# Attention inner loop of a transformer layer on eight cores: both query halves in one pass, with 1024-wide exponentials

## The chip, the cores and the metric

The kernel runs on all 8 cores of one Trainium2 chip (two dies of four cores). The metric is the device time of the slowest core in microseconds. Each core handles half of the 2048 positions of one of the four sequences (1024 query tokens) and computes keys and values for the whole sequence itself, so the cores don't exchange data.

## The reference

One layer: attention with rotary positions and a residual layer norm, then a mixture of experts and a second layer norm. What matters here is the attention.

```python
q, k, v = proj(Wq, bq), proj(Wk, bk), proj(Wv, bv)      # 16 heads of 128
q, k = _apply_rotary(q, cos, sin), _apply_rotary(k, cos, sin)
attn = jnp.einsum('bhqd,bhkd->bhqk', q, k) * scale
attn = jax.nn.softmax(attn, axis=-1)
out = jnp.einsum('bhqk,bhkd->bhqd', attn, v)
x = _layernorm(x + out_projection(out))
x = _layernorm(x + experts(x))                           # 8 experts, top 2
```

## The kernel before

Every engine's instructions are written out in one program order; a small scheduler (`Sched`) adds a semaphore wait wherever an operation reads or writes a named buffer that another engine touched. Within an engine the written order is the order of execution. PSUM is used as eight banks `pa0` to `pa7` of 128x512 f32, and `scr_bf` is a bf16 scratch of four 128x512 slots, named `sb0` to `sb3`.

Attention is `emit_group(gi)`, run for eight groups of two heads. A group does:

1. The V projection of both heads (L308, 256 matmuls of 256 columns into `pa4` and `pa5` in turn, each result copied out by ScalarE at L315, 16 blocks of 16 matmuls; group 0 has another form that runs while x arrives).
2. For each head (`hl` 0 and 1), the Q projection (`proj_rope(2, ...)`, 32 matmuls at L377 and L383 into `pa0` and `pa1`), the K projection (two rounds of 32 matmuls, K1 into `pa6` and `pa7`, K2 into `pa0` and `pa1`), each followed by evacuation on ScalarE (L354), squares (L359), a column sum on TensorE (L363) and its maximum on VectorE (L367), and the rotary step (L330, L335, L340, L345). At the end of K a bound on the scores is made (L410 to L430), which the exponentials use as their bias.
3. The attention of that head over 16 key chunks (`kc`) of 128. It goes through them twice, once for each half of 512 queries: `st_stage(0)`, then `st_stage(1)`. For each chunk it issues the scores matmul (`st_mm`, L440, into one of the four banks `pa4`, `pa5`, `pa0`, `pa1` in turn), the exponential on ScalarE (`st_exp`, L447, 128x512 out of PSUM into one of four slots), and two chunks behind it the row sum (`st_sum`, L453, into `pa7`) and the product with V (`st_pv`, L459, into `pa6`).
4. `epilogue(qb)` normalises one half: the reciprocal of one row of sums on VectorE (L493, 1x512), a matmul that spreads that row over 128 partitions (L495, into `pa3`), its copy (L498), the multiplication (L500), and the bias on ScalarE (L504). `epilogue(0)` stands inside `st_stage(1)`, ahead of the first sum of chunk 0; `epilogue(1)` stands at the end of the head. So the matmul L495 stands in TensorE's order ahead of the next work both times.

```python
st_stage(0)
st_stage(1, epi_hook=lambda: epilogue(0))
epilogue(1)
```

After the eight groups come the output projection (L544), the first layer norm, the router, the experts (L781, L798, L855) and the second layer norm.

Of the kernel before, what the change touches and what calls it, by code (L numbers as in the profile page):

```python
# [5 lines left out]
F32 = mybir.dt.float32  # L6
# [117 lines left out]
def build_program(debug=False):  # L124
# [72 lines left out]
    ew_sb = nc.alloc_sbuf_tensor("ew_sb", [128, 64], F32)  # L197
    m1_sb = nc.alloc_sbuf_tensor("m1_sb", [128, 8], F32)

    pa = [nc.alloc_psum_tensor(f"pa{i}", [128, 512], F32) for i in range(8)]  # L200

    S_ = Sched()
    S_.batch_sems.update({"cst", "gld", "st", "dbg", "dbg5"})
# [58 lines left out]
    def emit_group(gi):  # L262
# [56 lines left out]
        for hl in range(2):  # L319
# [114 lines left out]
                      "bkc", ck_sb, sk_sb, kbuf, koff,  # L434
                      [f"kb{hl}_{i}" for i in range(4)], finale=bound_finale)

            STB = (4, 5, 0, 1)

            def st_mm(t, kc, bank, qb, qoff=qoff, koff=koff):
                return t.matmul(  # L440
                    pa[bank].ap(),
                    kbuf.ap()[:, koff + kc * 128: koff + kc * 128 + 128],
                    qbuf.ap()[:, qoff + qb * 512: qoff + qb * 512 + 512],
                    start=True, stop=True)

            def st_exp(s, bank, slot):
                return s.activation(  # L447
                    scr_bf.ap()[:, slot * 512:(slot + 1) * 512],
                    pa[bank].ap(), AF.Exp, bias=mq_sb.ap()[:, 6:7],
                    scale=SCALE)  # L450

            def st_sum(t, kc, slot):
                return t.matmul(pa[7].ap(), ones_sq.ap(),  # L453
                                scr_bf.ap()[:, slot * 512:(slot + 1) * 512],
                                start=(kc == 0), stop=(kc == NDC - 1),
                                skip_group_check=True)

            def st_pv(t, kc, slot, hl=hl):
                return t.matmul(pa[6].ap(),  # L459
                                vbuf.ap()[:, kc * 256 + hl * 128:  # L460
                                          kc * 256 + hl * 128 + 128],
                                scr_bf.ap()[:, slot * 512:(slot + 1) * 512],
                                start=(kc == 0), stop=(kc == NDC - 1),
                                skip_group_check=True)

            def st_stage(qb, epi_hook=None):
                for kc in range(NDC):
                    bank = STB[kc % 4]
                    slot = kc % 4
                    T(lambda t, kc=kc, bank=bank, qb=qb, f=st_mm:  # L470
                      f(t, kc, bank, qb),
                      r=[f"kb{hl}_{kc // 4}", f"qb{hl}_{qb}"],
                      w=[f"pa{bank}"])
                    A(lambda s, bank=bank, slot=slot, f=st_exp: f(s, bank, slot),
                      r=[f"pa{bank}", "mq"], w=[f"sb{slot}"])
                    if kc == 2 and epi_hook is not None:
                        epi_hook()
                    if kc >= 2:
                        pkc = kc - 2
                        pslot = pkc % 4  # L480
                        T(lambda t, kc=pkc, slot=pslot, f=st_sum: f(t, kc, slot),
                          r=[f"sb{pslot}", "ones"], w=["pa7"])
                        T(lambda t, kc=pkc, slot=pslot, f=st_pv: f(t, kc, slot),
                          r=[f"sb{pslot}", f"vb{pkc}"], w=["pa6"])
                for pkc in (NDC - 2, NDC - 1):
                    pslot = pkc % 4
                    T(lambda t, kc=pkc, slot=pslot, f=st_sum: f(t, kc, slot),
                      r=[f"sb{pslot}", "ones"], w=["pa7"])
                    T(lambda t, kc=pkc, slot=pslot, f=st_pv: f(t, kc, slot),
                      r=[f"sb{pslot}", f"vb{pkc}"], w=["pa6"])  # L490

            def epilogue(qb):
                V(lambda v: v.reciprocal(rinv.ap(), pa[7].ap()[0:1, 0:512]),  # L493
                  r=["pa7"], w=["rinv"])
                T(lambda t: t.matmul(pa[3].ap(), ones_r_bf.ap()[0:1, 0:128],  # L495
                                     rinv.ap(), start=True, stop=True),
                  r=["rinv", "ones"], w=["pa3"])
                V(lambda v: v.tensor_copy(scr_f.ap()[:, 0:512], pa[3].ap()),  # L498
                  r=["pa3"], w=["sf0"])
                V(lambda v, hh=hh, qb=qb: v.tensor_tensor(  # L500
                    aog.ap()[:, hh * TL + qb * 512: hh * TL + qb * 512 + 512],
                    pa[6].ap(), scr_f.ap()[:, 0:512], ALU.mult),
                    r=["pa6", "sf0"], w=[f"ao{hh}"])
                A(lambda s, hh=hh, qb=qb: s.activation(  # L504
                    aog.ap()[:, hh * TL + qb * 512: hh * TL + qb * 512 + 512],
                    aog.ap()[:, hh * TL + qb * 512: hh * TL + qb * 512 + 512],
                    AF.Identity, bias=bvc.ap()[:, hh:hh + 1]),
                    r=[f"ao{hh}", "bvc"], w=[f"ao{hh}"])

            st_stage(0)  # L510
            st_stage(1, epi_hook=lambda: epilogue(0))
            epilogue(1)

    for gi in range(NH // 2):
        emit_group(gi)
# [493 lines left out]
```

How the kernel before makes its waits and increments, by code:

```python
    def replay(self, engname, engobj):  # L103
        wm = {}
        for o in self.stream[engname]:
            waits = {}
            for d in o["deps"]:
                if d["cnt"] is None:
                    continue
                val = (self.totals[d["sem"]]
                       if (d["dma"] and d["dma"] in self.batch_sems)
                       else d["cnt"])
                if waits.get(d["sem"], 0) < val:
                    waits[d["sem"]] = val
            wl = [(k, v) for k, v in waits.items() if wm.get(k, 0) < v]
            for k, v in wl:
                engobj.wait_ge(self.handles[k], v)
                wm[k] = v
            inst = o["fn"](engobj)
            if o["marked"]:
                inst.then_inc(self.handles[o["sem"]], 16 if o["dma"] else 1)
# [796 lines left out]
        @block.sync  # L918
        def _(s):
            S_.replay("sync", s)
            s.wait_ge(handles[("dma", "st")], st_total)
```

## Time and profile before

| | us |
|---|---|
| median of 2 runs | 3422.33 |
| lowest and highest of them | 3278.08 and 3566.58 |
| the profiled execution | 3279.23 |
| its span (slowest core) | 3277.5 |
| the spans of its eight cores | 3266.9 to 3277.5 |
| mean granted TensorE clock of the slowest core | 0.905 |

The profile is of the slowest core of one execution. Times in the rows are microseconds from the start of the span; PE is TensorE's matmuls, PEld its weight loads, DVE VectorE, ACT ScalarE. The granted clock (PEclk) is a share of 2.4 GHz: 1.00 is 2.4 GHz and 0.50 is 1.2 GHz. Matmuls are pipelined, so their starts give the pace, and a matmul's duration (0.38) is longer than the distance to the next one. The profiled execution agrees with the lower of the two runs.

### The profile page before, as it was taken

Reading aid. Unit: us, or ns where it says so; the run is one execution under the profiler, and the core shown is the slowest. Engines: PE = TensorE matmul, PEld = TensorE weight load, DVE = VectorE, ACT = ScalarE, POOL = GpSimd, SP = SyncE. Lnnn points to the kernel's source line nnn. Section 1 sums busy time; section 2 is a strip of 40 time slices with the busy share of each in tenths; the row PEclk is TensorE's granted clock in tenths of the full one; section 3 lists DMA queues with packets and bytes.
Section 4 is the critical chain, followed back from the end, with each engine's and each line's share of the span. In section 5 each row is a group of like instructions: output and inputs, shape, how many; then the busy total and the mean of one; then the engine's idle time right before and its main releaser. Section 6 shows DMA issues by size and latency. Waiting matters only on the chain.

```text
span 3277.5 us, 33185 instructions; the slowest of 8 cores (3266.9 to 3277.5 us)
## 1 busy us (share of the span) xinstructions
PE 2685.4 (82%) x12294; PEld 1227.7 (37%) x12294; DVE 893.7 (27%) x1428; ACT 711.6 (22%) x1116; POOL 170.4 (5%) x323
## 2 busy tenths in 40 slices
PE   4678787867777787777976999999999999898993
PEld 3225242423424252432422434343444434343441
DVE  0232323133232313233245131212222221312126
ACT  0433424343342433443210000000000000000021
POOL 1000000000000000000000010101010000101000
PEclk9878898888879898887977999999999999999996
DMA  8210100101010100000331444444443445444423
GB/s 149 33 26 14 26 14 14 22 5 25 13 26 14 26 14 13 14 7 7 65 58 30 78 62 76 71 71 71 66 74 63 77 61 79 63 71 68 68 46 115
DMA packets 50733, 155.38 MB, mean 47 GB/s; under 512 B 6162, under 2 KB 6290, under 8 KB 49298
## 3 DMA queue, kind: packets, MB, share of 16 engines
q0 software_dynamic: 47264, 142.69, 27.0%
q1 hardware_dynamic: 3314, 10.59, 0.9%
q8 instruction: 102, 1.67, 0.2%
q14 instruction: 53, 0.43, 0.0%
HBM read 287.54 MB, written 8.39 MB: 90 GB/s over the span
## 4 chain that ended last, share of the span: by engine, by line
PE 73%; DVE 10%; DMA 8%; issue 5%; ACT 3%; DVEq 0%; ACTq 0%; POOL 0%; POOLq 0%
PE pa L781 14%; PE pa L798 13%; PE pa L855 8%; PE pa L308 7%; DMA wslab<-w_t 6%; PE pa L377 6%; PE pa L383 6%; PE pa L453 4%; PE pa L440 4%; PE pa L459 4%; PE pa L544 3%; DVE rinv L493 3%; DMA R_bf<-x_t 2%; DVE vbuf L629 1%; PE pa L363 1%
## 5 line engine op out<-in xcount | busy, mean ns | idle before, releaser
L855 PE MATMUL pa<-aog,wslab 128*128 128x512 bf16 x2048 | 460.2, 380 | 56.4 <-DMA wslab<-w_t 55.8
L781 PE MATMUL pa<-xy,wslab 128*128 128x512 bf16 x2048 | 469.0, 389 | 0.0
L798 PE MATMUL pa<-xy,wslab 128*128 128x512 bf16 x2048 | 452.5, 379 | 0.0
L792 ACT ACTIVATE scr_bf<-pa 128x512 bf16<-128x512 f32 x128 | 69.5, 595 | 1326.8 <-PE pa L781 1326.8
L447 ACT ACTIVATE scr_bf<-pa,mq_sb 128x512 bf16<-128x512 f32 x512 | 332.5, 687 | 77.1 <-PE pa L440 75.3
L377 PE MATMUL pa<-R_bf,wslab 128*128 128x512 bf16 x768 | 314.0, 409 | 6.3 <-DMA wslab<-wq_t 6.3
L855 PEld LDWEIGHTS pa<-aog,wslab 128*128 128x128 bf16 x2048 | 194.3, 98 | 319.0 <-issue 99.1
L383 PE MATMUL pa<-R_bf,wslab 128*128 128x512 bf16 x768 | 312.0, 406 | 0.0
L781 PEld LDWEIGHTS pa<-xy,wslab 128*128 128x128 bf16 x2048 | 203.5, 100 | 254.9 <-issue 24.8
L798 PEld LDWEIGHTS pa<-xy,wslab 128*128 128x128 bf16 x2048 | 200.4, 98 | 241.6
L868 DVE TENSOR_TENSOR R_f<-pa,R_f 128x512 f32<-128x512 f32 x256 | 177.1, 692 | 342.3 <-PE pa L855 328.3
L813 DVE TENSOR_TENSOR scr_bf<-pa,scr_f 128x512 bf16<-128x512 f32 x128 | 87.9, 687 | 651.3 <-PE pa L798 651.3
L453 PE MATMUL pa<-scr_bf,ones_sq 128*128 128x512 bf16 x512 | 218.9, 428 | 24.7 <-ACT scr_bf L447 23.0
L459 PE MATMUL pa<-scr_bf,vbuf 128*128 128x512 bf16 x512 | 218.7, 427 | 21.4 <-DVE aog L500 21.4
L440 PE MATMUL pa<-qbuf,kbuf 128*128 128x512 bf16 x512 | 218.5, 450 | 0.0
L367 DVE TENSOR_REDUCE msc<-pa 1x1 f32<-1x512 f32 x96 | 65.1, 678 | 552.4 <-PE pa L363 552.4
L308 PE MATMUL pa<-wslab,R_bf 128*128 128x256 bf16 x1792 | 214.2, 286 | 0.0
L493 DVE RECIPROCAL rinv<-pa 1x512 bf16<-1x512 f32 x32 | 107.1, 3346 | 365.6 <-PE pa L453 365.6
L308 PEld LDWEIGHTS pa<-wslab,R_bf 128*128 128x128 bf16 x1792 | 183.0, 102 | 32.3 <-issue 3.1
L363 PE MATMUL pa<-scr_bf,ones_sq 128*128 128x512 bf16 x96 | 40.5, 422 | 161.7 <-ACT scr_bf L359 129.2
L377 PEld LDWEIGHTS pa<-R_bf,wslab 128*128 128x128 bf16 x768 | 80.0, 104 | 112.6 <-issue 37.3
L383 PEld LDWEIGHTS pa<-R_bf,wslab 128*128 128x128 bf16 x768 | 79.5, 104 | 102.9 <-issue 24.6
(120 smaller groups left out, 1581.0 us busy)
## 6 DMA issues: line engine op xcount, KB each, us to landing
wslab<-w_t POOLq DMA_DIRECT2D x128, 512.0 KB, 5.3
wslab<-w_t POOLq DMA_DIRECT2D x128, 256.0 KB, 3.8
wslab<-wv_t POOLq DMA_DIRECT2D x8, 1024.0 KB, 8.9
R_bf<-x_t POOLq DMA_DIRECT2D x16, 512.0 KB, 7.3
wslab<-wq_t POOLq DMA_DIRECT2D x8, 1024.0 KB, 9.0
wslab<-wk_t POOLq DMA_DIRECT2D x8, 1024.0 KB, 9.0
wslab<-wo_t POOLq DMA_DIRECT2D x16, 512.0 KB, 5.1
y<-R_f SPq DMA_DIRECT2D x16, 512.0 KB, 2.7
```

What stands on the lines that cost most here:

```text
L308: last = t.matmul(pa[bank].ap()[:, 0:256], R1_bf.ap()[:, dc * S + tc * 128: dc * S + tc * 128 + 128], wslab.ap()[:, 8192 + dc * 256: 8192 ...
L377: t.matmul(pa[pb[0]].ap(), wslab.ap()[:, wbase + dc * 128: wbase + dc * 128 + 128], R1_bf.ap()[:, dc * S + a * 512: dc * S + a * 512 + 512 ...
L383: return t.matmul(pa[pb[1]].ap(), wslab.ap()[:, wbase + dc * 128: wbase + dc * 128 + 128], R1_bf.ap()[:, dc * S + a * 512 + 512: dc * S + ...
L440: return t.matmul(pa[bank].ap(), kbuf.ap()[:, koff + kc * 128: koff + kc * 128 + 128], qbuf.ap()[:, qoff + qb * 512: qoff + qb * 512 + 512 ...
L447: return s.activation(scr_bf.ap()[:, slot * 512:(slot + 1) * 512], pa[bank].ap(), AF.Exp, bias=mq_sb.ap()[:, 6:7], scale=SCALE)
L453: return t.matmul(pa[7].ap(), ones_sq.ap(), scr_bf.ap()[:, slot * 512:(slot + 1) * 512], start=(kc == 0), stop=(kc == NDC - 1), skip_group ...
L459: return t.matmul(pa[6].ap(), vbuf.ap()[:, kc * 256 + hl * 128: kc * 256 + hl * 128 + 128], scr_bf.ap()[:, slot * 512:(slot + 1) * 512], s ...
L493: V(lambda v: v.reciprocal(rinv.ap(), pa[7].ap()[0:1, 0:512]), r=["pa7"], w=["rinv"])
L781: last = t.matmul(pa[nc2].ap(), wslab.ap()[:, W1OFF[s1] + dc * 128: W1OFF[s1] + dc * 128 + 128], xy.ap()[:, dc * TL + nc2 * 512: dc * TL + ...
L798: last = t.matmul(pa[4 + nc2].ap(), wslab.ap()[:, W3OFF[s1] + dc * 128: W3OFF[s1] + dc * 128 + 128], xy.ap()[:, dc * TL + nc2 * 512: dc * ...
L855: last = t.matmul(pa[wb + nc2].ap(), wslab.ap()[:, W2OFF[s2] + fc * 128: W2OFF[s2] + fc * 128 + 128], aog.ap()[:, fc * TL + nc2 * 512: fc ...
L868: V(lambda v, hc=hc, nc2=nc2, wb=wb: v.tensor_tensor(R1_f32.ap()[:, hc * TL + nc2 * 512: hc * TL + nc2 * 512 + 512], pa[wb + nc2].ap(), R1 ...
```

## The change

The two passes over the key chunks become one. For each chunk the scores of both query halves are made (two matmuls at L471 with the same keys), into two neighbouring banks which are now one tensor of 128x1024 (`pb0` holds what was `pa0` and `pa1`, `pb1` is `pa2` and `pa3`). One exponential (L478) covers both, 128x1024, from `pb[j]` into half of `scr_bf`, with j the parity of the chunk. The sums and V products (L450, L457, two of each) come one chunk behind instead of two; sums accumulate in `pa6` and `pa7`, products in `pa4` and `pa5`. So the scores are double buffered in pairs of banks where there were four single banks.

The epilogue comes once for each head, at its end: for each half a reciprocal of the whole 128x512 tile of sums on VectorE (L490; the sums are made with a matrix of ones, so all 128 partitions hold them), the multiplication (L493) and the bias (L497). The spreading matmul and its copy are gone.

```diff
-    pa = [nc.alloc_psum_tensor(f"pa{i}", [128, 512], F32) for i in range(8)]
+    pb = [nc.alloc_psum_tensor(f"pb{i}", [128, 1024], F32) for i in range(4)]
...
+    pa = [_PA(pb[i // 2], (i % 2) * 512) for i in range(8)]
...
-            def epilogue(qb):
-                V(lambda v: v.reciprocal(rinv.ap(), pa[7].ap()[0:1, 0:512]),
-                  r=["pa7"], w=["rinv"])
-                T(lambda t: t.matmul(pa[3].ap(), ones_r_bf.ap()[0:1, 0:128],
-                                     rinv.ap(), start=True, stop=True),
-                  r=["rinv", "ones"], w=["pa3"])
-                V(lambda v: v.tensor_copy(scr_f.ap()[:, 0:512], pa[3].ap()),
-                  r=["pa3"], w=["sf0"])
...
-            st_stage(0)
-            st_stage(1, epi_hook=lambda: epilogue(0))
-            epilogue(1)
...
+                    for qb in range(2):
+                        T(lambda t, kc=kc, j=j, qb=qb, qoff=qoff, koff=koff:
+                          t.matmul(
+                            pa[2 * j + qb].ap(),
+                            kbuf.ap()[:, koff + kc * 128: koff + kc * 128 + 128],
+                            qbuf.ap()[:, qoff + qb * 512: qoff + qb * 512 + 512],
+                            start=True, stop=True),
+                            r=[f"kb{hl}_{kc // 4}", f"qb{hl}_{qb}"],
+                            w=[f"pa{2 * j + qb}"])
+                    A(lambda s, j=j: s.activation(
+                        scr_bf.ap()[:, j * 1024:(j + 1) * 1024],
+                        pb[j].ap(), AF.Exp, bias=mq_sb.ap()[:, 6:7],
+                        scale=SCALE),
+                        r=[f"pa{2 * j}", f"pa{2 * j + 1}", "mq"],
+                        w=[f"sb{2 * j}", f"sb{2 * j + 1}"])
+                    if kc >= 1:
+                        sums_pvs(kc - 1)
+                sums_pvs(NDC - 1)
+
+            def epilogue_m():
+                for qb in range(2):
+                    V(lambda v, qb=qb: v.reciprocal(
+                        scr_f.ap()[:, qb * 512:(qb + 1) * 512],
+                        pa[6 + qb].ap()), r=[f"pa{6 + qb}"], w=[f"sf{qb}"])
+                    V(lambda v, qb=qb, hh=hh: v.tensor_tensor(
+                        aog.ap()[:, hh * TL + qb * 512: hh * TL + qb * 512 + 512],
+                        pa[4 + qb].ap(), scr_f.ap()[:, qb * 512:(qb + 1) * 512],
+                        ALU.mult), r=[f"pa{4 + qb}", f"sf{qb}"], w=[f"ao{hh}"])
...
+            st_merged()
+            epilogue_m()
```

On TensorE, in the middle of a head before the change, the order is this: the last sums and products of the first half, three scores of the second half, the spreading matmul, and only then the next sum.

```order
L453 MATMUL pa7<-scr_bf,ones_sq 128x512
L459 MATMUL pa6<-scr_bf,vbuf 128x512
L440 MATMUL pa4<-qbuf,kbuf 128x512
L440 MATMUL pa5<-qbuf,kbuf 128x512
L440 MATMUL pa0<-qbuf,kbuf 128x512
L495 MATMUL pa3<-rinv,ones_r_bf 128x512
L453 MATMUL pa7<-scr_bf,ones_sq 128x512
L459 MATMUL pa6<-scr_bf,vbuf 128x512
```

With the change TensorE's order at the start of a head's loop is the following, and it repeats in the same six from there on (four for a chunk, then two scores of the chunk after next). `pb3` holds the two banks of sums, `pb2` those of the products.

```order
L471 MATMUL pb0<-qbuf,kbuf 128x512 x2
L471 MATMUL pb1<-qbuf,kbuf 128x512 x2
L450 MATMUL pb3<-scr_bf,ones_sq 128x512
L457 MATMUL pb2<-scr_bf,vbuf 128x512
L450 MATMUL pb3<-scr_bf,ones_sq 128x512
L457 MATMUL pb2<-scr_bf,vbuf 128x512
L471 MATMUL pb0<-qbuf,kbuf 128x512 x2
```

The middle of the head with its L495 is gone, and a chunk's scores stand one chunk ahead of its sums, where they stood two ahead.

At the end of the first head of a group before the change, TensorE's order has the second spreading matmul ahead of the next head's Q projection:

```order
L453 MATMUL pa7<-scr_bf,ones_sq 128x512
L459 MATMUL pa6<-scr_bf,vbuf 128x512
L495 MATMUL pa3<-rinv,ones_r_bf 128x512
L377 MATMUL pa0<-R1_bf,wslab 128x512
L383 MATMUL pa1<-R1_bf,wslab 128x512
```

With the change the Q projection (now L386 and L392) follows the last V product:

```order
L450 MATMUL pb3<-scr_bf,ones_sq 128x512
L457 MATMUL pb2<-scr_bf,vbuf 128x512
L450 MATMUL pb3<-scr_bf,ones_sq 128x512
L457 MATMUL pb2<-scr_bf,vbuf 128x512
L386 MATMUL pb0<-R1_bf,wslab 128x512
L392 MATMUL pb0<-R1_bf,wslab 128x512
```

After the second head the V projection (now L317) follows in the same way, and its first two blocks write `pa4` and `pa5`, which are the two banks of `pb2`. On VectorE, the end of a head has these rows with the change, ahead of the maximum of the next head's Q (L376):

```order
L490 RECIPROCAL scr_f<-pb3 128x512
L493 TENSOR_TENSOR aog<-pb2,scr_f 128x512
L490 RECIPROCAL scr_f<-pb3 128x512
L493 TENSOR_TENSOR aog<-pb2,scr_f 128x512
L376 TENSOR_REDUCE msc<-pb2 1x1 x2
```

Both reciprocals now stand at the head's end, one behind the other, where one of them stood in its middle.

## Rows read from the trace of the kernel before

**Rows 1.** Stretch view, all of attention behind group 0's V; columns as in rows 3.

```profile
128.40:1553.00 1424.60, 1070.72 (x5011) 515.67 (x5009) 400.52 (x565) 554.49 (x881) 14.17 (x22) 0.85 0.09 16
```

**Rows 2.** Waits of TensorE: total us, times, longest us.

```profile
PE pa L495 <- DVE rinv L493: 97.9, 32, 3.4
...
PE pa L459 <- DVE aog L500: 21.4, 16, 1.4
```

**Rows 3.** Stretch view, one group: length, busy PE, PEld, DVE, ACT, POOL, PEclk, DMA share, GB/s.

```profile
648.17:687.65 39.48, 25.55 (x112) 10.88 (x110) 12.73 (x26) 9.53 (x15) 0.54 (x1) 0.91 0.14 27
...
690.54:694.50 3.96, 3.96 (x10) 1.43 (x11) 0.95 (x2) 2.39 (x4) 0.00 (x0) 0.50 0.00 0
...
768.54:805.41 36.87, 28.03 (x100) 10.13 (x98) 11.81 (x10) 22.84 (x34) 0.00 (x0) 0.78 0.00 1
805.41:835.86 30.45, 30.45 (x257) 26.24 (x257) 1.38 (x2) 6.31 (x16) 0.00 (x0) 0.92 0.00 1
```

**Rows 4.** Timeline, middle of a head: scores, reciprocal and three exponentials.

```profile
702.48 0.81 PE L440 MATMUL pa<-qbuf,kbuf 128*128 128x512 bf16 x3
702.53 3.35 DVE L493 RECIPROCAL rinv<-pa 1x512 bf16<-1x512 f32 x1 [10.93 <-PE pa L453]
703.00 1.84 ACT L447 ACTIVATE scr_bf<-pa,mq_sb 128x512 bf16<-128x512 f32 x3 [1.10 <-PE pa L440]
```

**Rows 5.** Timeline of the end of the same head, up to the next Q projection.

```profile
718.33 0.69 ACT L447 ACTIVATE scr_bf<-pa,mq_sb 128x512 bf16<-128x512 f32 x1
...
719.16 0.38 PE L453 MATMUL pa<-scr_bf,ones_sq 128*128 128x512 bf16 x1
...
723.13 0.58 PE L495 MATMUL pa<-rinv,ones_r_bf 1*128 1x512 bf16 x1 [3.38 <-DVE rinv L493]
...
723.65 0.61 PE L377 MATMUL pa<-R_bf,wslab 128*128 128x512 bf16 x1
```

**Rows 6.** Timeline of the start of a head's attention.

```profile
687.65 1.48 PE L440 MATMUL pa<-qbuf,kbuf 128*128 128x512 bf16 x3
...
688.42 1.28 ACT L447 ACT_TABLE_LOAD   x1 [2.50 <-PE pa L440]
...
690.54 0.58 PE L453 MATMUL pa<-scr_bf,ones_sq 128*128 128x512 bf16 x1 [1.41 <-ACT scr_bf L447]
```

**Rows 7.** By line and form: count, busy us, mean ns, idle before.

```profile
L447 ACT ACTIVATE scr_bf<-pa,mq_sb 128x512 bf16<-128x512 f32 x512 | 332.5, 687 | 77.1 <-PE pa L440 75.3 <-ACT scr_bf L447 0.9 <-PE pa L459 0.2
...
L359 ACT ACTIVATE scr_bf<-scr_bf 128x512 bf16<-128x512 bf16 x96 | 60.4, 629 | 8.8
...
L565 ACT ACTIVATE vbuf<-R_f 128x1024 bf16<-128x1024 f32 x16 | 16.9, 1057 | 94.5 <-DVE R_f L556 88.7 <-PE pa L544 5.8
```

**Rows 8.** By line and form, VectorE's reciprocals and multiplication.

```profile
L493 DVE RECIPROCAL rinv<-pa 1x512 bf16<-1x512 f32 x32 | 107.1, 3346 | 365.6 <-PE pa L453 365.6
...
L500 DVE TENSOR_TENSOR aog<-pa,scr_f 128x512 bf16<-128x512 f32 x32 | 22.1, 691 | 4.4 <-DVE scr_f L498 2.8
...
L699 DVE RECIPROCAL m_sb<-m_sb 128x8 f32<-128x8 f32 x1 | 0.2, 202 | 0.1
```

**Rows 9.** Timeline behind a Q projection: evacuation, sum, start of K1.

```profile
655.39 0.69 ACT L354 ACTIVATE scr_bf<-pa,bqc 128x512 bf16<-128x512 f32 x1 [6.59 <-PE pa L383]
...
656.95 0.38 PE L363 MATMUL pa<-scr_bf,ones_sq 128*128 128x512 bf16 x1 [1.70 <-ACT scr_bf L359]
...
658.99 0.38 PE L377 MATMUL pa<-R_bf,wslab 128*128 128x512 bf16 x1
```

**Rows 10.** Stretch view: a Q projection at full clock, and one behind an epilogue.

```profile
648.17:655.07 6.90, 6.90 (x34) 3.04 (x31) 0.00 (x0) 0.37 (x1) 0.54 (x1) 1.00 0.53 100
723.65:732.95 9.30, 9.30 (x33) 3.65 (x32) 1.38 (x2) 0.72 (x1) 0.00 (x0) 0.73 0.00 0
```

**Rows 11.** Timeline, the copies of two neighbouring V blocks.

```profile
834.37 0.37 ACT L315 CAST vbuf<-pa 128x256 bf16<-128x256 f32 x1 [1.37 <-PE pa L308]
836.12 0.37 ACT L315 CAST vbuf<-pa 128x256 bf16<-128x256 f32 x1 [1.37 <-PE pa L308]
```

More of the change, by code:

```diff
@@ L198, in build_program, with __init__, ap @@
     m1_sb = nc.alloc_sbuf_tensor("m1_sb", [128, 8], F32)
-    pa = [nc.alloc_psum_tensor(f"pa{i}", [128, 512], F32) for i in range(8)]
+    pb = [nc.alloc_psum_tensor(f"pb{i}", [128, 1024], F32) for i in range(4)]
+    class _PA:
+        def __init__(self, t, off):
+            self.t, self.off = t, off
+        def ap(self):
+            return self.t.ap()[:, self.off:self.off + 512]
+    pa = [_PA(pb[i // 2], (i % 2) * 512) for i in range(8)]
     S_ = Sched()
@@ L435, in emit_group @@
                       [f"kb{hl}_{i}" for i in range(4)], finale=bound_finale)
[L437 to L464, printed above, removed]
@@ L466, in st_stage @@
-            def st_stage(qb, epi_hook=None):
-                for kc in range(NDC):
[L468 to L490, printed above, removed]
@@ L492, in epilogue @@
-            def epilogue(qb):
-                V(lambda v: v.reciprocal(rinv.ap(), pa[7].ap()[0:1, 0:512]),
-                  r=["pa7"], w=["rinv"])
-                T(lambda t: t.matmul(pa[3].ap(), ones_r_bf.ap()[0:1, 0:128],
-                                     rinv.ap(), start=True, stop=True),
-                  r=["rinv", "ones"], w=["pa3"])
-                V(lambda v: v.tensor_copy(scr_f.ap()[:, 0:512], pa[3].ap()),
-                  r=["pa3"], w=["sf0"])
[L500 to L508, printed above, removed]
@@ L510, in emit_group, with st_merged, sums_pvs @@
-            st_stage(0)
-            st_stage(1, epi_hook=lambda: epilogue(0))
-            epilogue(1)
+            def st_merged():
+                def sums_pvs(kc):
+                    j = kc % 2
+                    for qb in range(2):
+                        T(lambda t, kc=kc, j=j, qb=qb: t.matmul(
+                            pa[6 + qb].ap(), ones_sq.ap(),
+                            scr_bf.ap()[:, j * 1024 + qb * 512:
+                                        j * 1024 + qb * 512 + 512],
+                            start=(kc == 0), stop=(kc == NDC - 1),
+                            skip_group_check=True),
+                            r=[f"sb{2 * j + qb}", "ones"], w=[f"pa{6 + qb}"])
+                        T(lambda t, kc=kc, j=j, qb=qb, hl=hl: t.matmul(
+                            pa[4 + qb].ap(),
+                            vbuf.ap()[:, kc * 256 + hl * 128:
+                                      kc * 256 + hl * 128 + 128],
+                            scr_bf.ap()[:, j * 1024 + qb * 512:
+                                        j * 1024 + qb * 512 + 512],
+                            start=(kc == 0), stop=(kc == NDC - 1),
+                            skip_group_check=True),
+                            r=[f"sb{2 * j + qb}", f"vb{kc}"], w=[f"pa{4 + qb}"])
+                for kc in range(NDC):
+                    j = kc % 2
+                    for qb in range(2):
[16 more added lines that the diff above has]
+                sums_pvs(NDC - 1)
@@ new lines, in epilogue_m @@
+            def epilogue_m():
+                for qb in range(2):
+                    V(lambda v, qb=qb: v.reciprocal(
[5 more added lines that the diff above has]
+                        ALU.mult), r=[f"pa{4 + qb}", f"sf{qb}"], w=[f"ao{hh}"])
+                    A(lambda s, hh=hh, qb=qb: s.activation(
+                        aog.ap()[:, hh * TL + qb * 512: hh * TL + qb * 512 + 512],
+                        aog.ap()[:, hh * TL + qb * 512: hh * TL + qb * 512 + 512],
+                        AF.Identity, bias=bvc.ap()[:, hh:hh + 1]),
+                        r=[f"ao{hh}", "bvc"], w=[f"ao{hh}"])
```

## Prediction

> **What bounds the kernel now.** I read the stretch view first, then TensorE's waits, then the timeline of one group of two heads. Attention behind group 0's V takes 1424.6 us, and TensorE is busy in 1070.7 of them at a mean granted clock of 0.85 [rows 1]. The reader is to see that it is the busiest engine and still idle for a quarter. The waits say where the change acts: the spreading matmul L495 waited 97.9 us for the reciprocal, twice in each head, and the V product behind it 21.4 us for the multiplication [rows 2]. The timeline shows what they cost beyond themselves. In one head the attention runs from 687.65 [rows 6] to the Q projection at 723.65 [rows 5], which is 36.0 us; the second head takes 36.9 [rows 3]. It has 96 matmuls. At full clock 32 matmuls of a Q projection take 6.90 us, 0.2156 each [rows 10], so 96 would be 20.7. The rest are the start, two reciprocals of 3.35, and stretches at half clock: behind a wait the matmuls run at 0.50 for some us, 3.96 of them in the stretch 690.54 to 694.50 [rows 3], and a Q projection behind an epilogue takes 9.30 in place of 6.90 [rows 10]. At half clock one matmul steps every (1.48 - 0.61)/2, 0.43 us [rows 5, 6].
>
> **The new loop, step by step.** The number of matmuls stays 96, so at full clock TensorE alone would take 6 x 0.2156 = 1.294 us for a chunk of both halves, as now. What is new is the exponential of 1024 columns and that the sums stand one chunk behind.
>
> Its duration: 1024 columns out of PSUM don't occur in the trace. From 512 to 1024 columns a square grows from 629 to 1057 ns [rows 7], 428 more; so I take 0.687 + 0.428 = 1.115 us. The ends are 1.057 (the 1024-wide row itself) and 2 x 0.687 = 1.374 (nothing saved).
>
> The latencies: a score starts at 702.48 and its exponential at 703.00, 0.52 behind (0.38 of matmul and 0.14) [rows 4]. An exponential that begins at 718.33 and takes 0.69 releases a sum at 719.16, 0.14 later [rows 5].
>
> The circle: the sums of chunk k start; the second score of chunk k+2 is the sixth matmul, 5 x 0.2156 = 1.078 later; its exponential starts 0.52 behind, takes 1.115, and releases the sums of k+2 after 0.14. That is 2.85 us for two chunks, or 1.43 for one, where TensorE has only 1.294 of work. So the loop is bound by a circle through both engines and TensorE idles 0.13 us per chunk. ScalarE by itself isn't the bound: three exponentials that wait for nothing are (1.84 - 0.69)/2 = 0.575 apart [rows 4], so wide ones would be some 1.0 apart. With four single banks the old loop had two chunks of lead and didn't wait.
>
> At half clock the circle is 5 x 0.43 + 0.61 + 0.14 + 1.115 + 0.14 = 4.2 for two chunks, against 12 x 0.43 = 5.2 of matmuls: there TensorE never waits, so nothing speaks against the clock coming back as it does now.
>
> **One head.** Count from its first score. Now the first sum comes at 690.54 - 687.65 = 2.89 [rows 6]. With the change the table load waits for the second score (+0.43) and the first exponential is 0.43 longer: 3.75. From there 92 matmuls are left. The clock came back 3.96 us behind the first sum [rows 3], and I take 4.5 because the change may meet it at any phase: 4.5/0.43 = 10.5 matmuls. The other 81.5 step at 1.43/6 = 0.238: 19.4 us. The last V product has been issued at 3.75 + 4.5 + 19.4 = 27.7. Now it is issued at 719.16 + 2 x 0.22 - 687.65 = 31.9 (a last sum and a last product [rows 5]), and TensorE then waits for L495 until 36.0.
>
> **Behind the first head of a group (8 times).** The Q projection starts at 27.7 instead of 36.0, at full clock, and ends at 34.6. On VectorE the wide reciprocal I take as 3.35, as the 1x512 one: with 8 columns on all 128 partitions it takes 202 ns, and (3346 - 202)/504 is 6.2 ns for each column, so the columns set it and not the partitions [rows 8]. From the first sum's end, 27.3: reciprocal to 30.7, multiplication to 31.5, reciprocal to 34.8, multiplication to 35.6, bias on ScalarE to 36.45. The evacuation of Q stands behind that bias on ScalarE, so it starts at 36.5 and not at 35.0. K1 starts 3.60 behind it [rows 9]: 40.0, which is 12.3 behind Q's start. It will run at half clock at first, since TensorE then stood for 3.4 us and 1 us; that costs 2.4, as the Q projection pays now [rows 10]. The rest is unchanged: an undisturbed projection part takes 39.48 [rows 3], of which 10.83 lie ahead of K1 (7.22 to 655.39 and 3.60 behind), leaving 28.65. So the next head's attention starts at 27.7 + 12.3 + 28.65 + 2.4 = 71.1. Now it starts at 768.54 - 687.65 = 80.9: 9.8 us saved. In two of the eight groups the projections now lose less to the clock, some 3 us, so the mean is 9.1.
>
> **Behind the second head (7 times).** The V projection's first block needs `pa4`, free at 31.5 (multiplication) + 0.14, and the second `pa5`, at 35.8. So TensorE waits 3.95, does 16 matmuls at half clock (3.4; 1.75 at full clock [rows 11]) and waits 0.7 again. I take half clock until 40.9, 5.1 us behind the second block's start, a little more than the 4.5 of a head's start because of that second wait. Done by then: 1.75 + (40.9 - 35.8)/2 = 4.3 us of full-clock work out of 16 x 1.75 = 28.0; the next Q projection starts at 64.6. Now: 36.87 + 30.45 = 67.3 [rows 3]. Saved: 2.7.
>
> **Behind the last head (once).** The output projection starts at 27.7 with heads 0 to 14, 30 matmuls (6.5 us), then waits for the last head's bias until 36.5. Now it starts at 36.6 and at half clock, which costs 2.4. Saved: 6.5 + 2.4 = 8.9.
>
> **Sum.** 8 x 9.1 + 7 x 2.7 + 8.9 = 100.6 us. The profiled execution took 3279.23 with a span of 3277.5: 3179. The shown median of 3422.33 is halfway between its two runs, and the profiled execution agrees with the lower (3278.08); my number is for an execution like that one. The DMAs for the weights wait for the same projections as now and have the whole head to land (DMA share 0.09 in attention [rows 1]), so I cost them at nothing; the experts' part moves as a whole.
>
> **Rivals.** (a) The wide exponential saves nothing: 1.374, the circle is 1.56 for a chunk, 0.13 more over some 14 chunks of 16 heads: 29 us, 3208. For it: no row has 1024 columns out of PSUM. Against: the squares.
>
> (b) The circle is shorter than I make it and TensorE binds: 1.294, 14 x 16 x 0.136 = 30 us less, 3149. It needs latencies 0.28 us shorter in two chunks than the rows show.
>
> (c) Slower: the small idle time in each chunk keeps the granted clock at half. Then a head's 92 matmuls take 39.6 and not 23.9: 15.7 x 16 = 251, and 3430. What decides is the step of a chunk in the full loop: at 1.43 + 100/256 = 1.82 us the gain is gone, at 2.08 it is 2% slower, and at half clock it is 2.57. Against it: the undisturbed projection part holds 0.91 though TensorE is busy in 25.55 of 39.48 us there [rows 3], and the new loop has it busy for 90%. The Trainium skill says otherwise: "TensorE: Matmul & The Clock Gate", section "A second HAM failure mode: psum-queue depth-cycling", has a kernel whose TensorE idles briefly between groups while it cycles through PSUM banks, and whose clock then swings between the levels. By that rule the result is this rival's, or a part of it; by the rows here, pauses as short as these leave it alone, and I follow the rows.
>
> (d) The wide reciprocal depends on the partitions. If it took 6.7, both kinds of head end would be 6.7 later: 16 x 6.7 = 107, 3286, no change. The 128x8 row speaks against it.
>
> **How the numbers follow.** The forecast has 0.70, (a) 0.10, (b) 0.09, (c) 0.05, (d) 0.06. A measurement tells about 2% from no change, 65.6 us, so faster means below 3214: the forecast, (b) and most of (a), 0.86. Same: (d) and the rest of (a), 0.09. Slower: (c), 0.05. The forecast's own spread is some 25 us: 1 us more of half clock costs 0.44 us in a loop and half of it elsewhere, about 14 us over 32 places, and 0.05 in the circle's step another 11. From 3140 to 3235 takes in (a) and most of (b) and leaves out (c) and (d).
>
> **What would show it.** In the changed profile: exponentials of 1024 columns x256 with a mean near 1115 ns; a step of 1.43 us per chunk at a granted clock of 1.00, with the sums waiting for the exponential in each chunk; VectorE reciprocals of 128x512 x32 at 3.35; no wait for L495; the Q projection behind a first head right behind the last V product, and K1 at half clock; a wait of 4 us in front of V and one below 1 us behind its first block; 27.7 us from first score to last product. A step above 1.8 us, a clock of 0.5 within the loop, or reciprocals well above 3.35 would make the forecast wrong.

## The result and the profile after

The changed kernel took 3187.1 us (median of 11 runs, lowest 3184.24); the ratio to the kernel before is 0.9708, with a 95% interval of 0.9683 to 0.9733. Its profiled execution took 3184.24 us against 3279.23: 95.0 us less, where 100.6 were forecast. The shown median of before, 3422.33, is no reference for it, since one of its two runs (3566.58) was disturbed. The forecast of 3179 was made from, and for, an execution like the profiled one. Read against 3422.33, as the drop of 243 us that the line of numbers then implies, it is wrong by more than a factor of two.

The stretch view of one group with the change answers to [rows 3] and [rows 10]. Its columns are the same: length, busy PE, PEld, DVE, ACT, POOL, PEclk, DMA share, GB/s. The stretches are projections of the first head, its attention, all from there to the second head's attention, that attention with the wait behind it, and V.

```profile
613.04:655.72 42.68, 28.71 (x112) 11.70 (x110) 12.73 (x26) 9.54 (x15) 0.54 (x1) 0.86 0.13 25
655.72:684.04 28.32, 25.50 (x97) 8.97 (x96) 4.11 (x7) 19.00 (x17) 0.00 (x0) 0.85 0.00 1
684.04:728.13 44.09, 28.56 (x111) 11.61 (x110) 20.35 (x30) 10.49 (x16) 1.40 (x2) 0.86 0.28 48
728.13:760.01 31.88, 25.14 (x97) 8.83 (x96) 7.92 (x9) 19.05 (x18) 0.00 (x0) 0.87 0.00 1
760.01:790.34 30.33, 29.64 (x257) 25.68 (x258) 3.81 (x2) 6.87 (x17) 0.00 (x0) 0.95 0.00 1
```

The attention of a first head, up to the next Q projection, went from 36.0 to 28.3 here. The projections in the first row went the other way: 39.48 at a clock of 0.91 before, 42.68 at 0.86 now, with no instruction of theirs changed.

The costliest groups by line and form show the two durations that [rows 7] and [rows 8] only bounded:

```profile
L478 ACT ACTIVATE scr_bf<-pb,mq_sb 128x1024 bf16<-128x1024 f32 x256 | 283.6, 1114 | 105.8 <-PE pb L471 104.8
...
L490 DVE RECIPROCAL scr_f<-pb 128x512 f32<-128x512 f32 x32 | 107.3, 3352 | 376.9 <-PE pb L450 376.9
```

The wide exponential takes 1114 ns (1115 forecast) and the wide reciprocal 3352 (3346 for the single row): the columns set its time, not the partitions. The loop at full clock, in the timeline of the same head:

```profile
664.41 0.38 PE L450 MATMUL pb<-scr_bf,ones_sq 128*128 128x512 bf16 x1
...
665.27 0.59 PE L471 MATMUL pb<-qbuf,kbuf 128*128 128x512 bf16 x2
665.99 0.38 PE L450 MATMUL pb<-scr_bf,ones_sq 128*128 128x512 bf16 x1
666.02 1.11 ACT L478 ACTIVATE scr_bf<-pb,mq_sb 128x1024 bf16<-128x1024 f32 x1 [0.18 <-PE pb L471]
...
667.28 0.38 PE L450 MATMUL pb<-scr_bf,ones_sq 128*128 128x512 bf16 x1
...
668.85 0.38 PE L450 MATMUL pb<-scr_bf,ones_sq 128*128 128x512 bf16 x1
...
670.15 0.38 PE L450 MATMUL pb<-scr_bf,ones_sq 128*128 128x512 bf16 x1
```

The first sums of five successive chunks start at 664.41, 665.99, 667.28, 668.85 and 670.15. The steps are 1.58 and 1.29 in turn, 2.87 us for two chunks. One of the two is TensorE's own six matmuls; the other holds the whole gap of the circle. (In four of the sixteen heads the gap is shared out between the two steps, as 1.44 and 1.42 or 1.50 and 1.37; the two together stay at 2.87.) ScalarE idles 0.18 us ahead of the exponential at 666.02, waiting for scores, and TensorE idles ahead of the sums: neither engine is the bound.

And the head's end, to be held against [rows 5]:

```profile
683.67 3.36 DVE L490 RECIPROCAL scr_f<-pb 128x512 f32<-128x512 f32 x1 [24.00 <-PE pb L450]
...
687.74 3.35 DVE L490 RECIPROCAL scr_f<-pb 128x512 f32<-128x512 f32 x1
...
692.04 0.72 ACT L497 ACTIVATE aog<-aog,bvc 128x512 bf16<-128x512 bf16 x1 [3.41 <-DVE aog L493]
692.67 0.67 ACT L363 ACTIVATE scr_bf<-pb,bqc 128x512 bf16<-128x512 f32 x1
...
694.31 0.38 PE L372 MATMUL pb<-scr_bf,ones_sq 128*128 128x512 bf16 x1 [3.20 <-ACT scr_bf L368]
```

The Q projection ran from 684.04, but its evacuation (L363) stood on ScalarE behind the second bias, which ended at 692.76, so TensorE stood 3.20 us. The forecast had 3.4 us for this pause, as the price of two reciprocals in a row.

### The profile page after: what moved, and what is told of

Read it like the earlier page. It is cut to its first block, busy times and chain, and to the rows that moved or that the text cites. A ratio compares the mean times of both kernels' runs of the same rounds, so it can differ in the third digit from the quotient of the medians.

```text
span 3182.6 us, 32055 instructions; the slowest of 8 cores (3175.1 to 3182.6 us)
## 1 busy us (share of the span) xinstructions
PE 2648.8 (83%) x12262; PEld 1207.4 (38%) x12262; DVE 870.1 (27%) x1396; ACT 661.0 (21%) x860; POOL 173.2 (5%) x323
## 4 chain that ended last, share of the span: by engine, by line
PE 70%; DVE 11%; DMA 9%; issue 5%; ACT 5%; DVEq 0%; ACTq 0%; POOL 0%; POOLq 0%
PE pb L773 14%; PE pb L790 14%; PE pb L847 8%; DMA wslab<-w_t 6%; PE pb L317 6%; PE pb L386 5%; PE pb L392 5%; PE pb L450 4%; DVE scr_f L490 3%; PE pb L457 3%; PE pb L471 3%; PE pb L536 3%; DMA R_bf<-x_t 2%; ACT scr_bf L478 1%; DVE vbuf L621 1%
## 5 line engine op out<-in xcount | busy, mean ns | idle before, releaser
L847 PE MATMUL pb<-aog,wslab 128*128 128x512 bf16 x2048 | 460.3, 380 | 56.7 <-DMA wslab<-w_t 55.8
L773 PE MATMUL pb<-xy,wslab 128*128 128x512 bf16 x2048 | 467.8, 388 | 0.0
L790 PE MATMUL pb<-xy,wslab 128*128 128x512 bf16 x2048 | 452.5, 379 | 0.0
L847 PEld LDWEIGHTS pb<-aog,wslab 128*128 128x128 bf16 x2048 | 194.6, 98 | 318.9 <-issue 99.3
L386 PE MATMUL pb<-R_bf,wslab 128*128 128x512 bf16 x768 | 312.8, 407 | 3.3 <-ACT vbuf L305 3.3
L392 PE MATMUL pb<-R_bf,wslab 128*128 128x512 bf16 x768 | 310.7, 405 | 0.0
L478 ACT ACTIVATE scr_bf<-pb,mq_sb 128x1024 bf16<-128x1024 f32 x256 | 283.6, 1114 | 105.8 <-PE pb L471 104.8
L773 PEld LDWEIGHTS pb<-xy,wslab 128*128 128x128 bf16 x2048 | 203.3, 100 | 253.3 <-issue 22.3
L790 PEld LDWEIGHTS pb<-xy,wslab 128*128 128x128 bf16 x2048 | 200.5, 98 | 241.5
L317 PE MATMUL pb<-wslab,R_bf 128*128 128x256 bf16 x1792 | 208.1, 280 | 31.7 <-DVE aog L493 31.7
L450 PE MATMUL pb<-scr_bf,ones_sq 128*128 128x512 bf16 x512 | 206.6, 403 | 26.5 <-ACT scr_bf L478 16.7
L490 DVE RECIPROCAL scr_f<-pb 128x512 f32<-128x512 f32 x32 | 107.3, 3352 | 376.9 <-PE pb L450 376.9
L457 PE MATMUL pb<-scr_bf,vbuf 128*128 128x512 bf16 x512 | 205.9, 402 | 0.0
L317 PEld LDWEIGHTS pb<-wslab,R_bf 128*128 128x128 bf16 x1792 | 179.2, 101 | 62.0 <-issue 36.9
L376 DVE TENSOR_REDUCE msc<-pb 1x1 f32<-1x512 f32 x96 | 65.1, 678 | 491.7 <-PE pb L372 490.5
L471 PE MATMUL pb<-qbuf,kbuf 128*128 128x512 bf16 x512 | 174.5, 426 | 19.7 <-DVE scr_f L344 19.7
L372 PE MATMUL pb<-scr_bf,ones_sq 128*128 128x512 bf16 x96 | 42.0, 438 | 173.7 <-ACT scr_bf L368 139.7
L386 PEld LDWEIGHTS pb<-R_bf,wslab 128*128 128x128 bf16 x768 | 80.0, 104 | 107.6 <-issue 32.2
L392 PEld LDWEIGHTS pb<-R_bf,wslab 128*128 128x128 bf16 x768 | 79.6, 104 | 104.5 <-issue 25.9
```

The costliest lines, as they stand in the source:

```text
L317: last = t.matmul(pa[bank].ap()[:, 0:256], R1_bf.ap()[:, dc * S + tc * 128: dc * S + tc * 128 + 128], wslab.ap()[:, 8192 + dc * 256: 8192 ...
L386: t.matmul(pa[pb[0]].ap(), wslab.ap()[:, wbase + dc * 128: wbase + dc * 128 + 128], R1_bf.ap()[:, dc * S + a * 512: dc * S + a * 512 + 512 ...
L392: return t.matmul(pa[pb[1]].ap(), wslab.ap()[:, wbase + dc * 128: wbase + dc * 128 + 128], R1_bf.ap()[:, dc * S + a * 512 + 512: dc * S + ...
L450: T(lambda t, kc=kc, j=j, qb=qb: t.matmul(pa[6 + qb].ap(), ones_sq.ap(), scr_bf.ap()[:, j * 1024 + qb * 512: j * 1024 + qb * 512 + 512], s ...
L457: T(lambda t, kc=kc, j=j, qb=qb, hl=hl: t.matmul(pa[4 + qb].ap(), vbuf.ap()[:, kc * 256 + hl * 128: kc * 256 + hl * 128 + 128], scr_bf.ap( ...
L471: t.matmul(pa[2 * j + qb].ap(), kbuf.ap()[:, koff + kc * 128: koff + kc * 128 + 128], qbuf.ap()[:, qoff + qb * 512: qoff + qb * 512 + 512] ...
```

## The experiments

Two theories were at stake. One: the gain comes from the epilogue, which no longer stands in TensorE's way, and the merged loop with its wide exponentials costs some of it back, because a circle through both engines is too tight. The other: fewer and wider exponentials in a merged pass are what pays.

**The width alone** (e1). Each wide exponential is split in two.

```diff
-                    A(lambda s, j=j: s.activation(
-                        scr_bf.ap()[:, j * 1024:(j + 1) * 1024],
-                        pb[j].ap(), AF.Exp, ...
+                    for qb in range(2):
+                        A(lambda s, j=j, qb=qb: s.activation(
+                            scr_bf.ap()[:, (2 * j + qb) * 512: ... + 512],
+                            pa[2 * j + qb].ap(), AF.Exp, ...
```

> The changed kernel, with each 128x1024 exponential split into two of 128x512 and nothing else altered. Theory (the circle through both engines binds the loop, 2.87 us for two chunks measured, and the long exponential is its largest part): each half then goes round by itself, 3 to 5 matmul steps + 0.52 + 0.69 + 0.14, at most 2.4 us for two chunks, so TensorE's own 2.59 binds. Step 1.43 -> 1.30 us per chunk, 14 x 16 x 0.136 = 30 us less: about 3155, ratio to before 0.962. Rival (fewer, wider exponentials are what pays, by relieving ScalarE): no faster than the changed kernel's 3185 and rather slower, with ScalarE busy 512 x 0.687 = 352 us in place of 284.

Measured: 3124.0, ratio 0.9533 (0.9519 to 0.9547), some 60 us less than the changed kernel. Its timeline has no gap left:

```profile
639.80 0.38 PE L450 MATMUL pb<-scr_bf,ones_sq 128*128 128x512 bf16 x1
...
641.09 0.38 PE L450 MATMUL pb<-scr_bf,ones_sq 128*128 128x512 bf16 x1
...
642.39 0.38 PE L450 MATMUL pb<-scr_bf,ones_sq 128*128 128x512 bf16 x1
```

The first and second of a chunk's sums both carry L450. Six matmuls lie between 639.80 (the second sum of a chunk) and 641.09, and six more to 642.39: a step of 1.295 us per chunk. In this order of the loop the wide exponentials are a loss by themselves. The gain is twice the 30 us of the loop, and the stretch view says where the rest is:

```profile
589.77:629.25 39.48, 25.55 (x112) 10.86 (x110) 12.72 (x26) 9.54 (x15) 0.54 (x1) 0.91 0.14 27
629.25:654.26 25.01, 23.80 (x98) 9.81 (x97) 4.27 (x7) 21.44 (x33) 0.00 (x0) 0.86 0.00 1
```

Over the sixteen heads the last product comes 24.9 us behind the first score on average, where it came at 27.7: 44 us in all. Of the 2.75 us of each head, 0.7 are a first exponential that ends earlier (first sum 3.07 us behind the first score, not 3.80) and 2.0 lie behind it, in the loop. The projections behind V are back at 39.48 and 0.91 in the group shown, and within 0.04 us of that in five of the seven groups; on average they take 39.8 us and not 42.1, another 16 us.

**The lead alone** (e2). Wide exponentials, but the scores of the chunk after next go ahead of the sums, and the exponentials write a ring of four slots.

```diff
-                    if kc >= 1:
-                        sums_pvs(kc - 1)
-                sums_pvs(NDC - 1)
...
+                    A(lambda s, j=j, m=m: s.activation(
+                        xy.ap()[:, m * 1024:(m + 1) * 1024],
...
+                scores(0)
+                scores(1)
+                for kc in range(NDC):
+                    if kc + 2 < NDC:
+                        scores(kc + 2)
+                    sums_pvs(kc)
```

> The changed kernel, with wide exponentials kept, but the scores of chunk k+2 issued ahead of the sums of chunk k; the exponentials go into a ring of four 1024-wide slots (in xy, unused during attention) so that they needn't wait for the sums. Theory (lead, not width): the circle is 0.14 + 0.22 + 0.52 + 1.115 = 2.0 us for two chunks, so TensorE's 1.294 per chunk binds: 30 us less than the changed kernel, about 3155, ratio 0.962. Rival (ScalarE or the PSUM read of two banks binds by itself at 1.43): no change, 3185, ratio 0.971.

Measured: 3123.8, ratio 0.9531 (0.9515 to 0.9547), the same as e1 within 0.2 us. The exponentials still take 1114 ns. So neither ScalarE nor the read of two banks binds; the order of the sums and scores does, together with the two slots more that the new order needs (no run has one without the other). Two rows of the changed kernel, the first from its list of waits and the second from its groups by line, show how little of this such a list can tell:

```profile
PE pb L450 <- ACT scr_bf L478: 16.7, 33, 0.8
...
L450 PE MATMUL pb<-scr_bf,ones_sq 128*128 128x512 bf16 x512 | 206.6, 403 | 26.5 <-ACT scr_bf L478 16.7
```

In e2's list the sums no longer wait; its scores wait 7.1 us for exponentials in its place. But the 16.7 us are not the loop's 30. In the timeline 8.4 of them are ahead of the first sum of each of the sixteen heads, about 0.52 each, and nearly all the rest is ahead of a head's last sums. The loop's own gaps are at most 0.12 us each there in nearly all cases, where every pair of chunks loses 0.28 (2.87 less 2 x 1.294): an idle time is counted from the modelled end of a matmul, 0.38 behind its start, and so hides 0.16 us (0.38 less the step of 0.2156). Gaps as short as 0.12 are in none of the 33 waits of the first row; they are the 9.8 us by which the total of the second, 26.5, is larger. The steps between starts show the loss, the waits do not.

**The epilogue alone** (e3). The kernel before with the wide reciprocal and without spreading and copy, banks and passes unchanged.

```diff
-                V(lambda v: v.reciprocal(rinv.ap(), pa[7].ap()[0:1, 0:512]),
-                T(lambda t: t.matmul(pa[3].ap(), ones_r_bf.ap()[0:1, 0:128],
-                V(lambda v: v.tensor_copy(scr_f.ap()[:, 0:512], pa[3].ap()),
...
+                V(lambda v, qb=qb: v.reciprocal(
+                    scr_f.ap()[:, qb * 512:(qb + 1) * 512], pa[7].ap()),
...
```

> The kernel before with its two passes and narrow exponentials; only the epilogue is altered: reciprocal of the whole 128x512 tile of sums in place of the one row, no spreading matmul, no copy. Theory (the gain is at the head ends): TensorE goes on at once behind each head, at full clock, 4.05 + 2.4 = 6.4 us less for each of 16 heads, and the wait in the middle of the head gets 1.3 us shorter: 16 x 7.7 = 123, less some for half clock met elsewhere: 3155 to 3175, ratio 0.962 to 0.969, so as good as the whole change or better. Rival (the merged pass is the source of the gain): only a small part of the 95 us, 3240 or more, ratio above 0.988.

Measured: ratio 0.9660 (0.9641 to 0.9680), 3166.7 in the profiled execution. So this small part of the change is worth slightly more than all of it (0.9708), by some 18 us. The spreading matmul and its copy go together here; no run prices one alone. What stays in the middle of its heads:

```profile
PE pa L453 <- DVE scr_f L493: 44.0, 16, 2.8
...
PE pa L459 <- DVE aog L496: 5.5, 16, 0.4
```

**The merged pass alone** (e4). The changed kernel's loop with the old epilogue for both halves.

> The changed kernel's merged loop, but with the old epilogue (1x512 reciprocal, spreading matmul, copy, multiplication, bias) for both halves at the head's end. Theory: two reciprocals and their spreading now stand in TensorE's order ahead of the next work, which starts at 36.5 us behind the first score in place of 27.9 (Q) or 31.9 (V), and at half clock: about 7.3 us more for each of 8 heads, 4.8 for 7, 9 for the last: 100 us, which gives back the whole gain: 3285, ratio 1.00. Rival (the merged pass pays): between the two kernels, 3230 or less, ratio below 0.985.

Measured: 3284.8, ratio 1.0016 (0.9993 to 1.0039). The whole gain is gone. TensorE's wait for the narrow reciprocals is longer than it was before (127.1 against 97.9 in [rows 2]), since both now stand at the head's end:

```profile
PE pb L493 <- DVE rinv L490: 127.1, 32, 5.0
```

With e3 this settles the source of the 95 us: the epilogue. The merged pass was worth nothing with the old one.

**Two passes, own banks** (e5). What the merged pass does for the wide reciprocal is to give each half its own accumulators. So e3 got them too.

```diff
-                return t.matmul(pa[7].ap(), ones_sq.ap(),
+                return t.matmul(pa[(7, 3)[qb]].ap(), ones_sq.ap(),
...
-                return t.matmul(pa[6].ap(),
+                return t.matmul(pa[(6, 2)[qb]].ap(),
```

> Two passes and narrow exponentials as before, the wide reciprocal without a spreading matmul, and the second half of the queries gets accumulators of its own (pa2, pa3), so that nothing in the middle of a head waits for VectorE. Theory (the merged pass was needed only to get the epilogue out of the middle, and own banks do that too, with one reciprocal at the head's end instead of two): against the two-pass kernel with the wide reciprocal (3164), 3.1 us of waiting and some 1.7 us of half clock go in each head, 4.8 x 16 = 77: 3087, ratio 0.942, give or take 18 for where the clock falls. Rival (a merged pass is better for TensorE in itself): no better than 3124, the merged pass with narrow exponentials.

Measured: ratio 0.9656 (0.9637 to 0.9675), 3167.3 in the profiled execution, nothing gained on e3. The theory missed a queue. The sums no longer wait for VectorE, but they wait for exponentials, 68.3 us in all where e3 has 23.0:

```profile
PE pa L453 <- ACT scr_bf L447: 68.3, 49, 2.3
```

The timeline of the middle of a head:

```profile
663.71 3.36 DVE L493 RECIPROCAL scr_f<-pa 128x512 f32<-128x512 f32 x1 [11.70 <-PE pa L453]
664.19 1.84 ACT L447 ACTIVATE scr_bf<-pa,mq_sb 128x512 bf16<-128x512 f32 x3 [1.10 <-PE pa L440]
...
667.18 0.69 DVE L496 TENSOR_TENSOR aog<-pa,scr_f 128x512 bf16<-128x512 f32 x1
667.96 0.72 ACT L501 ACTIVATE aog<-aog,bvc 128x512 bf16<-128x512 bf16 x1 [1.93 <-DVE aog L496]
668.59 1.82 ACT L447 ACTIVATE scr_bf<-pa,mq_sb 128x512 bf16<-128x512 f32 x3
669.40 0.38 PE L453 MATMUL pa<-scr_bf,ones_sq 128*128 128x512 bf16 x1 [2.28 <-ACT scr_bf L447]
```

TensorE waits for an exponential (L447), and that exponential waits for nothing but its place: ahead of it on ScalarE stands the bias of the first half (L501), which waits for the reciprocal and the multiplication. The wait had moved from TensorE's order into ScalarE's.

**The bias moved** (e8). One call goes from chunk 2 to chunk 10 of the second pass.

```diff
                     if kc == 2 and epi_hook is not None:
                         epi_hook()
+                    if kc == 10 and epi_hook is not None:
+                        epilogue_bias(0)
...
+            def epilogue_bias(qb):
...
             epilogue(1)
+            epilogue_bias(1)
```

> The two-pass kernel with own banks came out at 3165 and not 3087: its profile shows sums waiting 68 us for exponentials, and in ScalarE's order the bias of the first half, which waits for reciprocal and multiplication (4.1 us), stands ahead of the fourth exponential of the second half. This kernel is that one with the bias alone moved eight chunks later. Theory (that bias blocks ScalarE, and TensorE behind it): no wait in the middle of a head, last V product 25.2 us behind the first score in place of 30.6, 16 x 5.4 = 86 less: 3079, ratio 0.939, give or take 18 for where the clock falls. Rival (the second half is held by something else, its banks or the reciprocal): 3165.

Measured: ratio 0.9472 (0.9445 to 0.9500), 3103.6 in the profiled execution: some 60 us for the place of one instruction (64 between the profiled executions, 60 by the ratios), where 86 were expected. The last V product is issued 26.7 us behind the first score on average and not 25.2; over 16 heads that is 24 us, nearly all that is missing. A part of it is in its list of waits: the sums still wait 35.6 us for exponentials, of which the kernel before and e3 have 23.0. The other 12.6 are two waits in each head, of 0.55 us where the second half starts and of 0.23 behind the bias in its new place. V now follows at full clock and at once, but for one pause of 1.8 us for ScalarE's copy of a block (the last row, from the list of waits):

```profile
698.27:725.46 27.19, 24.88 (x98) 9.62 (x97) 7.78 (x8) 22.38 (x34) 0.00 (x0) 0.85 0.00 0
725.46:755.40 29.94, 28.10 (x257) 24.96 (x256) 4.05 (x2) 6.11 (x16) 0.00 (x0) 1.00 0.01 2
...
PE pa L308 <- ACT vbuf L315: 12.9, 7, 1.8
```

**Half clock priced** (e6, e7, e9). Three kernels were filled with matmuls whose results nobody uses, in TensorE's pauses within and behind the projections.

```diff
+                def warm_mm():
+                    T(lambda t: t.matmul(
+                        pa[5].ap(), ones_sq.ap(), R1_bf.ap()[:, 0:512],
+                        start=True, stop=True),
...
+                    for _ in range(WARM[(nt, nq)]):
+                        warm_mm()
...
```

> The changed kernel with extra matmuls (ones with x, into the unused pa5, their result unused) in TensorE's pauses behind the evacuations of Q and K (6 and 3 of them, 11 and 6 behind K2) and 16 ahead of the bound's matmul. They add work and take no wait away. Theory (half clock behind these pauses costs time): attention starts at full clock, 2.4 us less in each of 16 heads; K1 behind a head's first Q no longer falls, 2.6 x 7, nor some of those behind a second one, up to 14: about 70 us less than the changed kernel, 3115, ratio 0.951. Rival (the clock is not set by these pauses, or its cost is hidden): the same 3185 or more, since 45 matmuls per head are added.

Measured: ratio 0.9566 (0.9543 to 0.9589), 3134 in the profiled execution, 50 us less than the changed kernel though 51 matmuls per head were added (12262 matmuls became 13078; the 45 in the expectation was a miscount). The granted clock of its cores rose from 0.918 to 0.958. 70 were expected. Its stretches, as projections behind a first head, the attention that follows, and projections behind V:

```profile
657.82:698.34 40.52, 36.05 (x162) 15.25 (x161) 20.41 (x30) 10.49 (x16) 1.40 (x2) 1.00 0.29 52
698.34:725.37 27.03, 23.79 (x96) 8.71 (x95) 3.84 (x7) 19.11 (x17) 0.00 (x0) 0.94 0.00 1
...
759.83:798.74 38.91, 35.90 (x163) 15.36 (x161) 12.78 (x26) 9.54 (x15) 0.54 (x1) 1.00 0.15 28
```

The projections gave more than was expected of them: on average 43.7 us became 40.4 behind the eight first heads and 42.1 became 39.0 behind V, 49 us in all for at most 32. The attention gave less: its last product came 0.7 us earlier on average, 12 us in all for 38, since the clock still fell in 13 of the 16 heads, only later, beside the unfilled wait of 1.6 us at the start of the attention. The wait in front of V isn't filled either and stays (32.3 us in all for the multiplication, against 31.7). And from the last head's first score to the end it took 8 us longer.

> The two-pass kernel with own banks and the same extra matmuls in the pauses. Theory: the two gains add up, 3087 less about 2.2 x 16 at the starts of attention and some 10 in the projections: 3040, ratio 0.928. Rival (the gain of one takes that of the other): 3087.

Measured: ratio 0.9454 (0.9431 to 0.9477), 3093.4 in the profiled execution, not 3040. This expectation was built on the 3087 that e5 didn't reach. Against e5 as it was, the filling saved 74.

> The same with the extra matmuls in TensorE's pauses. The filled two-pass kernel took 3093 with the blocked ScalarE. Theory: 3.0 us of waiting goes in each head and no half clock follows it, 16 x 3.0 = 48 or more: 3030 to 3045, ratio 0.927, faster than every kernel so far. Rival: no change from 3093.

Measured: ratio 0.9335 (0.9305 to 0.9365), 3058.5 in the profiled execution, the fastest of all: 220 us less than the kernel before and 126 less than the changed one. It is 14 to 28 us above what was expected. Against e7 the last product came 2.5 us earlier in each head, where 3.0 were reckoned, which is 8 us of them; the rest stays open.

| kernel | loop | epilogue | ratio to before |
|---|---|---|---|
| the change | merged, wide | wide reciprocals | 0.971 |
| e4 | merged, wide | old | 1.002 |
| e3 | two passes | wide reciprocals | 0.966 |
| e1 | merged, narrow | wide reciprocals | 0.953 |
| e2 | merged, wide, more lead | wide reciprocals | 0.953 |
| e5 | two passes, own banks | wide reciprocals | 0.966 |
| e8 | two passes, own banks | the same, bias placed later | 0.947 |
| e6 | merged, wide, pauses filled | wide reciprocals | 0.957 |
| e7 | as e5, pauses filled | wide reciprocals | 0.945 |
| e9 | as e8, pauses filled | the same, bias placed later | 0.934 |

## Why the prediction was right or wrong

The mechanisms of the forecast were right but for two terms of its sum, and for what its number was to be read against. The half clock behind the wait in front of V was put at 9.2 us and measured 3.0. The projections behind V were put at no change and became 2.6 us longer in each of seven groups. These two nearly cancel. And 3179 stood against a median that it was not made for. Term by term:

**The loop.** 2.85 us for two chunks was forecast and 2.87 measured; the exponential at 1115 ns was right to 1 ns, and the latencies were those of the rows. e1 and e2 each break the circle at another place and both arrive at 1.29. The same numbers decide rivals (a) and (b): the exponential is not at 1.374, and the step of the loop is not at TensorE's 1.294.

**The head.** The next Q projection was forecast 27.7 us behind the first score; over the eight first heads it came at 27.3 to 28.6, 27.9 on average. The first sum came at 3.80 for 3.75.

**Behind the first head.** 9.1 us in each of 8 groups were forecast. Measured from first score to first score it went from 80.2 to 71.6 on average, 8.6: 69 us for the 73.

**Behind the second head.** 2.7 us in each of 7 groups were forecast, 19 in all; the distance from first score to the next Q projection went from 67.1 to 62.2, 4.9 each and 35 in all. The step that failed is "I take half clock until 40.9", 9.2 us of it. The V row of the changed kernel has a clock of 0.95 over 30.33 us, which is 3.0 us at half clock (the clock is short by 5%, and half clock is short by 50%, so it held for a tenth of the time). In the case shown the clock was back 3.2 us behind V's first matmul, and the pause of 0.7 behind the first block, which I had let put off that moment, came after it.

**The projections behind V.** The forecast had them unchanged: "an undisturbed projection part takes 39.48". It is the term that is missing in the sum. The forecast gave no reason for this. They took 41.2 to 43.1 in the seven groups, 42.1 on average against 39.5: 18 us lost in all. The instructions and the pauses of 1.7 and 1.0 us behind the evacuations are the same; only the granted clock differs, 0.86 for 0.91. With e1, whose projections are the same code again, they take 39.8 on average, and with e8 40.2. In e6, where matmuls fill the pauses, the clock is 1.00 and they take 39.0: the loss does come from half clock behind the pauses. Why the same pauses cost more in one kernel than in another is not shown. The likely reading is that it depends on when they fall, so that a kernel whose parts before them get shorter or longer can lose or regain 2.6 us in each group through that alone; but no run shifted the pauses by themselves.

**The last head.** 8.9 forecast; from the first score of the last head to the end it took 1761.1 before and 1751.4 with the change, 9.7 less.

The sum of these is 69 + 35 - 18 + 9.7 = 95.7, and 95.0 was measured (the rest lies ahead of the first head). That the total came within 6 us of the forecast is in part luck: two errors of 16 and 18 us cancel.

**Rivals.** (c) was the one on the slow side: once the clock had come back, 6.4 to 8.5 us behind a head's first score, it stayed at 1.00 to the end of the loop in all sixteen heads, with a loss of 0.14 us per chunk. The Trainium skill's rule of "TensorE: Matmul & The Clock Gate", "A second HAM failure mode: psum-queue depth-cycling", which would have made this rival the result, was not borne out for gaps this short: each of the 43 falls of the clock between the first head and the last of the changed kernel stands beside a pause of TensorE of 1.7 us or more. (d) fell with the 3352 ns. What the forecast never asked is whether the merged pass was needed: it costed the change as one thing, and e3 shows that the epilogue's part alone gives all of it.

**The reference point.** The number 3179 was for an execution like the profiled one, and the text said so; against those 3279.23 the measured change is 95% of the forecast one. Against the median of 3422.33 it is a forecast of 7.1% for a measured 2.9%. The step that failed there is to have given a number next to that median which doesn't refer to it; a ratio, 0.969 for the 0.9708 measured, would have been free of it.

## What to carry to other kernels

A loop that goes back and forth between two engines has three bounds, not two: each engine's own work, and the circle of work and latencies divided by the number of buffers in flight; making an instruction longer to save its fixed cost lengthens the circle, and the cure is lead (issue the next scores ahead of the sums) rather than width. An epilogue belongs out of every in-order queue that feeds the loop, and all of its instructions count: here taking the spreading matmul and its copy out was worth 111 us (3277.6 to 3166.7), and moving the little bias on ScalarE another 60 in a kernel whose second half had banks of its own. When two parts of a change can be made apart, price them apart.

## What the runs showed that I had not expected

Unused matmuls in the pauses made the kernel faster: 50 us in the changed kernel, some 45 between e8 and e9, with the mean granted clock going from 0.918 to 0.958 and from about 0.93 to 0.967. It is a way to buy back half clock where the pause itself can't go. What the filling costs by itself no run shows; in these kernels it was less than what it gave.

The other is how far the time can move through the clock alone. The same projections behind V took 39.5 us on average in the kernel before, 39.8 in e1 and 42.1 with the change; over seven groups that is more than half a per cent of the whole, from code that no one touched.
